# One signal of TensorE for two sparse steps, and none of its own for the dense chunks

## The edit

The window product of a sparse step now adds to `summed` only at odd steps, by two, and at the last step, by one. The windows use both halves of each of two 512-column areas, so that four steps have a window each, and TensorE waits for `added` at even steps only. VectorE makes the one-hots of two steps at every even step. The semaphore `chunk_done` is gone: whoever waited for a dense chunk waits for the sparse step in which it ends (`steps_of`). The tile parts at the edge of a block change their order, and some tiles move to a later step. GpSimd's wait at L922 is as it was, on the same semaphore.

```diff
--- before.py
+++ after.py
@@ -371,7 +371,8 @@
 
         pp = [ctx.enter_context(nc.psum_tensor(f"pp{n}", [P, 1024], f32)) for n in range(4)]
-        win = [pp[0][:, 0:512], pp[0][:, 512:1024]]
+        window_at = lambda i: pp[0][:, i // 2 % 2 * 512 + i % 2 * SW:i // 2 % 2 * 512 + (i % 2 + 1) * SW]
+        window_x = pp[0][:, 0:WIN]
         hist = pp[1][:, 512:512 + NT]
         node_ps = [pp[2], pp[3]]
 
@@ -461,8 +462,7 @@
         tab_made, TAB0 = srcf_ready, 2
         unit_hot, sliced, evicted = rel_ready, src_up, src_down
         HOT0 = SLICED0 = EVICTED0 = NQ
-        chunk_done, unit_added = w_up, rel_down
-        DONE0, ADDED0 = NQ, NQ + 1
+        unit_added, ADDED0 = rel_down, NQ + 1
         held_made, HELD0 = weighted, HALVES * NG
         top_made, rest_made, mid_made, low_made = a_act, a_dve, b_act, b_dve
         TOP0, REST0, MID0, LOW0 = 2, 9, 4, 14
@@ -634,10 +634,13 @@
                 product_ends.append(product_ends[-1] + weight_of[q])
         products_by = lambda step: sum(e * DENSE_STEPS <= step * whole_weight for e in product_ends[1:])
         last_step = lambda q: min(i for i in range(DENSE_STEPS) if products_by(i + 1) >= (q + 1) * TB * PARTS)
+        steps_of = lambda chunks_done: last_step(chunks_done - 1) + 1 if chunks_done > 0 else 0
         made_by = lambda b: chunk_of(0, b, 0) if b < BLOCKS - len(MADE_BY) else MADE_BY[b - BLOCKS]
         block_step = [0] + [last_step(made_by(b + 1)) - 1 for b in range(BLOCKS - 1)]
         tile_step = [block_step[n // TB - 1] + n % TB * (block_step[n // TB] - block_step[n // TB - 1]) // TB if n >= TB else -1
                      for n in range(TILES)]
+        freed_by = lambda b: steps_of(BANKS * (b - 1) if b < BLOCKS - 4 else BANKS * (b - 3))
+        tile_step = [max(at, freed_by(n // TB) + freed_by(n // TB) % 2 - 2) for n, at in enumerate(tile_step)]
         tiles_by = lambda step: sum(t <= step for t in tile_step) + (step >= tile_step[-1] + 1)
         FILL = EROWS // (EP * TURNS)
         FILLS = EROWS // (EP * FILL)
@@ -759,7 +762,7 @@
                 for q in range(CHUNKS):
                     b, c = chunk_at(q)
                     n = b // NB * BANKS + c
-                    sp.wait_ge(chunk_done, DONE0 + (layer - 1) * CHUNKS + max(q - (RING - 1), 0))
+                    after(sp, summed, (layer - 1) * SPARSE + steps_of(q - (RING - 1)))
                     sp.dma_start(ring[:, q % RING, 0:TB * COLS[n]], counts_of[n][b % NB]).then_inc(chunk_in[q % RING], 16)
 
             store_table(1)
@@ -1191,7 +1194,7 @@
                         act.wait_ge(unit_added, ADDED0 + (layer - 1) * NU + SLOTS * T0[BANKS])
                     else:
                         freed = BANKS * (b - 1) if b < BLOCKS - 4 else BANKS * (b - 3)
-                        act.wait_ge(chunk_done, DONE0 + (layer - 1) * CHUNKS + max(freed, 0))
+                        after(act, summed, (layer - 1) * SPARSE + steps_of(freed))
                     act.activation(x3(b, j)[:, 0, :], X[:, n % NT, :], ACT.Copy,
                                    scale=in_scale[:, layer - 1, n % NT:n % NT + 1] if layer < 3 else 1.0).then_inc(top_made, 1)
 
@@ -1200,15 +1203,17 @@
                     act.activation(x3(n // TB, n % TB)[:, 1, :], rest[:, n % 3, :], ACT.Copy).then_inc(mid_made, 1)
 
                 def hold(c):
-                    act.wait_ge(chunk_done, DONE0 + (layer - 1) * CHUNKS + chunk_of(0, NB - 1, c) + 1)
+                    act.wait_ge(summed, (layer - 1) * SPARSE + steps_of(chunk_of(0, NB - 1, c) + 1))
                     act.activation(held[c], bank[c][:, 0:COLS[c]], ACT.Copy).then_inc(held_made, 1)
 
                 for n in range(TILES + 1):
+                    if n and n % TB == 0:
+                        middle_part(n - 1)
                     if 0 <= n - HOLD_TILE < BANKS:
                         hold(n - HOLD_TILE)
                     if n < TILES:
                         top_part(n)
-                    if n:
+                    if n % TB:
                         middle_part(n - 1)
                     if layer == 1 and n % 2 == 0 and n // 2 < FILLS:
                         fill(n // 2)
@@ -1482,9 +1487,9 @@
                 m.then_inc(unit_summed, 1)
 
             def sums(layer):
-                def window(at, rs, of, chunks, width):
+                def window(to, rs, of, chunks):
                     for k in range(chunks):
-                        i = pe.matmul(win[at][:, 0:width], msg[:, rs, k, :], of[:, k, :],
+                        i = pe.matmul(to, msg[:, rs, k, :], of[:, k, :],
                                       start=(k == 0), stop=(k == chunks - 1))
                     return i
 
@@ -1501,19 +1506,20 @@
                             pe.wait_ge(unit_added, ADDED0 + (layer - 1) * NU)
                         if b == NB:
                             pe.wait_ge(held_made, HELD0 + (layer - 1) * BANKS + c + 1)
-                    i = pe.matmul(bank[c][:, 0:COLS[n]].rearrange("p (k w) -> p k w", w=PACK * w), x3(b, h)[:, part3, :],
+                    pe.matmul(bank[c][:, 0:COLS[n]].rearrange("p (k w) -> p k w", w=PACK * w), x3(b, h)[:, part3, :],
                                   ring[:, q % RING, 0:TB * COLS[n]].rearrange("p (k h w) -> p k h w", h=TB, w=PACK * w)[:, :, h, :],
                                   start=(b % NB == 0 and at == 0), stop=(b % NB == NB - 1 and at == TB * PARTS - 1))
-                    if at == TB * PARTS - 1:
-                        i.then_inc(chunk_done, 1)
 
                 for step in range(SPARSE):
                     for m in range(products_by(step), products_by(step + 1)):
                         products(m)
                     pe.wait_ge(msg_in[step % SLOTS], msg_at(layer, step))
-                    after(pe, added, (layer - 1) * SPARSE + step - 1)
+                    if step % 2 == 0:
+                        after(pe, added, (layer - 1) * SPARSE + max(step - 2, 0))
                     pe.wait_ge(hot_ready, (layer - 1) * SPARSE + step + 1)
-                    window(step % 2, step % SLOTS, hot[:, step % 3, :, :], chunks_in(step), SW).then_inc(summed, 1)
+                    i = window(window_at(step), step % SLOTS, hot[:, step % 3, :, :], chunks_in(step))
+                    if step % 2 or step == SPARSE - 1:
+                        i.then_inc(summed, step % 2 + 1)
 
                 pe.wait_ge(added, layer * SPARSE)
@@ -1525,7 +1531,7 @@
                             with pe.Fori(0, n):
                                 pe.wait_ge(x_hot, 1)
                                 pe.sem_clear(x_hot)
-                                window(0, 0, hot_x, KC, WIN).then_inc(x_sum, 1)
+                                window(window_x, 0, hot_x, KC).then_inc(x_sum, 1)
 
             sums(1)
 
@@ -2037,9 +2043,9 @@
                         j = dve.tensor_scalar(hot[:, i % 3, k, :], iota[:, WIN - SW:WIN], rel_t[:, at:at + 1], None, ALU.is_equal)
                     j.then_inc(hot_ready, 1)
 
-                def add_window(at, base, width):
-
-                    return dve.tensor_tensor(acc[:, ds(base, width)], acc[:, ds(base, width)], win[at][:, 0:width], ALU.add)
+                def add_window(of, base, width):
+
+                    return dve.tensor_tensor(acc[:, ds(base, width)], acc[:, ds(base, width)], of, ALU.add)
 
                 def rest_part(n):
                     b, j, t = n // TB, n % TB, n % NT
@@ -2058,9 +2064,11 @@
                     dve.tensor_tensor(x3(b, j)[:, 2, :], rest[:, n % 3, :], x3(b, j)[:, 1, :], ALU.subtract).then_inc(low_made, 1)
 
                 def tile_parts(n):
+                    if n % TB == 0 and n:
+                        low_part(n - 1)
                     if n < TILES:
                         rest_part(n)
-                    if 0 < n <= TILES:
+                    if n % TB:
                         low_part(n - 1)
 
                 def add_units(u0, u1, windows):
@@ -2074,7 +2082,7 @@
                         of = bank[c] if p else held[c]
                         if u == SLOTS * T0[n]:
                             if p:
-                                dve.wait_ge(chunk_done, DONE0 + (layer - 1) * CHUNKS + chunk_of(p, NB - 1, c) + 1)
+                                dve.wait_ge(summed, first_window + steps_of(chunk_of(p, NB - 1, c) + 1))
                             else:
                                 dve.wait_ge(held_made, HELD0 + (layer - 1) * BANKS + c + 1)
                         if u == u0:
@@ -2095,8 +2103,9 @@
                 make_hot(0)
                 done, made = 0, TB
                 for i in range(SPARSE):
-                    if i < SPARSE - 1:
-                        make_hot(i + 1)
+                    if i % 2 == 0:
+                        for n in range(i + 1, min(i + 3, SPARSE)):
+                            make_hot(n)
                     for n in range(made, tiles_by(i)):
                         tile_parts(n)
                     made = tiles_by(i)
@@ -2107,7 +2116,7 @@
```

(4 more changed lines are left out.)

## The computation

```python
agg = jax.ops.segment_sum(msgs, edge_dst, num_segments=n)       # layer 1, msgs = feats[edge_src] * norm
h = jax.ops.segment_sum(xs[s], d, num_segments=N)               # layer 2
agg = jax.ops.segment_sum(x[src], dst, num_segments=x.shape[0]) # layer 3
```

## Baseline

| | us |
|---|---|
| median of 3 runs (lowest to highest) | 6575.32 (6569.08 to 6586.27) |
| profiled execution | 6579.68 |
| its span | 6577.9 |
| TensorE busy | 4970.2 (76%) |
| GpSimd busy | 4211.1 (64%) |
| VectorE busy | 3658.8 (56%) |
| ScalarE busy | 2370.9 (36%) |

### Profiler output for the unedited kernel

One profiled execution on the slowest core, in us unless ns is written; L12 is line 12 of the kernel. 1 busy time (PEld: TensorE's weight loads), 2 busy tenths in 40 slices (PEclk: granted clock), 3 DMA queues, 4 the chain that ended last, 5 costly groups with the idle time before them and its releaser, 6 DMA issues. The chain is left out here.

```text
span 6577.9 us, 121958 instructions
## 1 busy us (share of the span) xinstructions
PE 4970.2 (76%) x31703; PEld 3391.8 (52%) x31704; DVE 3658.8 (56%) x13167; ACT 2370.9 (36%) x7333; POOL 4211.1 (64%) x4233
## 2 busy tenths in 40 slices
PE   1676677777777699829999833771999994999996
PEld 1445455545544488716655533661555553665555
DVE  5786677777778677753343365337334336324335
ACT  3344445556666588831111011335111112111104
POOL 0677777777777600047777766674777774777773
PEclk6898888888889899959999966995999996999998
DMA  8765566676678688779996512774666664656663
GB/s 189 166 127 129 128 136 147 151 159 164 163 164 181 165 238 238 208 228 296 279 250 203 162 40 70 195 195 142 201 199 209 200 209 137 201 197 206 205 200 92
DMA packets 984634, 1178.63 MB, mean 179 GB/s; under 512 B 226973, under 2 KB 848653, under 8 KB 984244
## 3 DMA queue, kind: packets, MB, share of 16 engines
q1 hardware_dynamic: 480450, 715.24, 39.7%
q0 software_dynamic: 132000, 264.37, 13.7%
q10 hardware_dynamic: 371794, 194.27, 11.7%
HBM read 795.90 MB, written 365.24 MB: 177 GB/s over the span
## 5 line engine op out<-in xcount | busy, mean ns | idle before, releaser
L925 POOL DMA_INDIRECT work<-table,src_t x2097 | 1998.0, 953 | 678.1 <-issue 625.2
L1504 PE MATMUL pp<-shared 128*128 128x504 bf16 (+6 forms) x9990 | 1927.4, 347 | 250.9 <-DVE shared L2058 134.3
L962 POOL DMA_INDIRECT bucket_rows<-work,idx x1564 | 1587.9, 1015 | 520.2 <-issue 453.4
L1504 PEld LDWEIGHTS pp<-shared 128*128 128x128 bf16 x9990 | 949.3, 100 | 1065.7 <-issue 148.8
L1391 PE MATMUL pp<-acc 128*128 128x130 f32 x3128 | 521.7, 319 | 341.7 <-ACT work L1105 332.3
L2042 DVE TENSOR_TENSOR acc<-acc,pp 128x80 f32 x525 | 125.0, 238 | 1123.6 <-PE pp L1487 1109.6
L1391 PEld LDWEIGHTS pp<-acc 128*128 128x128 f32 x3128 | 477.7, 224 | 441.8 <-ACT work L1105 334.4
L1487 PE MATMUL pp<-work 128*128 128x80 f32 x4194 | 565.9, 279 | 161.9 <-DMA work<-table,src_t 148.4
L1487 PEld LDWEIGHTS pp<-work 128*128 128x128 f32 x4194 | 550.8, 197 | 264.2 <-DMA work<-table,src_t 209.6
L1131 ACT ACTIVATE shared<-pp 128x490 bf16<-128x490 f32 (+11 forms) x1128 | 542.3, 555 | 194.7 <-PE pp L1435 139.1
L1200 ACT ACTIVATE shared<-shared 128x128 bf16<-128x128 f32 x555 | 168.7, 304 | 999.8 <-DVE shared L2049 626.1
(11 more groups left out here) (408 smaller groups left out, 7843.0 us busy)
## 6 DMA issues: line engine op xcount, KB each, us to landing
shared<-bucket_rows SPq DMA_DIRECT2D x220, 520.0 KB
shared<-counts SPq DMA_DIRECT2D x126, 882.0 KB
shared<-counts SPq DMA_DIRECT2D x126, 840.0 KB
acc<-rel_rows SPq DMA_DIRECT2D x391, 128.0 KB
work<-table,src_t POOLq DMA_INDIRECT x2097
expert_rows<-zeros ACTq DMA_DIRECT2D x65, 516.0 KB
shared<-counts SPq DMA_DIRECT2D x42, 798.0 KB
shared<-counts SPq DMA_DIRECT2D x42, 787.5 KB
```

The source lines that it names most:

```text
L925: pool.indirect_dma_start(out=msg[:, i % SLOTS, k, :], out_offset=None, in_=table, in_offset=bass.IndirectOffsetOnAxis(ap=src_t[:, at:at + ...
L962: pool.indirect_dma_start(out=bucket_rows, out_offset=bass.IndirectOffsetOnAxis(ap=idx[:, s, k:k + 1], axis=0), in_=rows0[:, s % 3, k, :], ...
L1504: i = pe.matmul(bank[c][:, 0:COLS[n]].rearrange("p (k w) -> p k w", w=PACK * w), x3(b, h)[:, part3, :], ring[:, q % RING, 0:TB * COLS[n]]. ...
```

## On the chip

The edit cost 1.2% of the run time.

The changed kernel took 6657.65 us (median of 6 runs, 6652.95 to 6673.49), beside 6579.43 us of the kernel before: 1.0125 times as long, 95% interval 1.011 to 1.014 (the two medians alone give 1.0119). Forecast were 6590 us, and 6575 to 6608.

The account below looks back on a forecast made before the run. The prediction took GpSimd's gathers to set the pace in layers 1 to 3. It added 5 us for late slots and 10 us for longer layer ends to 6575 us: 6590 us, 6575 to 6608 in 8 of 10 cases.

Parts of the forecast that it names:

- the gathers set the pace: Layers 1 to 3: GpSimd's gathers bound the time, in layer 3 at 1.25 us a gather, 5.0 us a step.
- signals and waits saved on TensorE: TensorE, layers 1 to 3: saving them would only let it wait longer for gathered rows; counted as nothing.
- late slots of GpSimd: Early layer 1: GpSimd refills an even step's slot one TensorE step later, about 5 us; hidden in mid layers 2 and 3.
- longer ends of the layers: VectorE adds one more window and six units after the last signal: 3.2 to 3.8 us a layer, about 10 us in three.
- TensorE's slack in layer 3: Layer 3: TensorE stood still 53.1 us waiting for gathered rows, while GpSimd's idle time put down to TensorE was 5.2 us.
- The two waits: Early layer 1: GpSimd waited for TensorE 2.78 us at step 14 and 2.13 us at step 15, as the prediction numbered them.
- The way to a clearly slower time: VectorE's late odd-step one-hots cost 0.5 us a pair, 32 pairs in each of three layers: 6638 us; any slowdown over 0.3%: 0.27.

## Afterwards

### Why the prediction was wrong

The main cause: with the dense chunks' own signal gone, SyncE waits for the end of a pair of sparse steps before it reloads a place of the ring of four count matrices. The loads start late, TensorE waits for counts, and in layer 1, where ScalarE's queue writes zeros into other tables at the same time (the zero fills), TensorE falls so far behind that GpSimd's gathers, which set the pace, have to wait for it: 70.4 us there instead of 16.6. With only this wait put back on the chunk's own end, the changed kernel took 6568.99 us, 1.0013 times the kernel before instead of 1.0125: about nine tenths of the loss, 1.12% or some 74 us, come back. With only this wait made late in the kernel before, that kernel took 1.0107 times as long.

- The step that failed: the prediction said that the gathers set the pace, that signals and waits saved on TensorE would only let it wait longer for rows, and so counted nothing there; as costs it added up late slots of GpSimd and longer ends of the layers, and no more. That the gathers set the pace was right: 1.25 us a gather, before and after. But the chunks' signal that TensorE no longer sends also released SyncE, and the later reload of the ring was left out of the sum, at nothing and without a reason. TensorE's wait for counts went from 4.0 to 55.0 us in layer 1, and from none to 31.3 and 29.3 us in layers 2 and 3.
- The prediction relied on TensorE's slack in layer 3, 53.1 us of waiting for gathered rows. This slack was real, and it covered the loss there: GpSimd waited 8.0 us for TensorE in layer 3 after the change, 5.2 before. It was read in layer 3 and taken for the whole. In layer 1 TensorE had 34.5 us of it, and needed more.
- Why layer 1: there the zero fills run while SyncE's queue loads counts. In the kernel before, the median of a layer's first 100 loads of counts took 8.6 us from issue to landing in layer 1, and 4.5 us in layer 3, which has no fills. From 2900 to 3400 us, in layer 1, the fills' queue took 41.9% of the time of the 16 DMA engines and the counts' queue 43.9%. The Trainium skill, "DMA: Bandwidth & Descriptors", section "Queues, rings and completion order", says that an engine takes turns between the queues that have work for it. The trace agrees in so far as both queues were served in the same stretch; the order of single packets is shown by no run here. With the fills written once more in layer 3, GpSimd's wait there rose from 8.0 to 69.7 us in the changed kernel, and the time to 1.0169 times that of the kernel before; the kernel before with the same fills stayed at 1.0006.
- The prediction counted about 5 us in layer 1 because GpSimd's slots come free a step later. They were not there: with the ring put back and the slots still late, GpSimd's wait for TensorE in layer 1 was 14.2 us, 16.6 before. The two waits from which it worked this out belong to steps 20 and 21 of the layer, and not to 14 and 15 as it says; the first of the two is the even one either way, so the estimate stays the same. But the late slots make the late ring dearer: with the slots alone let go at every step and the ring still late, the time was 1.0068 times the kernel before. So the price of the late slots depends on the ring, and a term for them by themselves does not give it.
- The prediction expected each layer's end to get 3.2 to 3.8 us longer, about 10 us in three, as VectorE adds one more window and its units after the last signals. That was right in kind and near in size: from the last gather to the last added unit the layers took 3.1 to 3.5 us more, 9.8 us in all. With the ring put back, what was left over was 6568.99 - 6559.35 = 9.6 us, though the interval there reaches from 0.0003 to 0.0023, some 2 to 15 us.
- The way to a clearly slower time that the prediction thought strongest was that VectorE makes one-hots late, 6638 us. The measured 6657.65 us is nearer to this than to the forecast, but by chance, as the cause was another. In layer 1 TensorE's wait for one-hots rose from 12.3 to 19.0 us, and with the ring put back it was 12.5 us, with VectorE's pairs unchanged.

What stays open: the kernel before with the ring late (1.0107) lost more than the changed kernel with the slots put back (1.0068), though both have a late ring and slots let go at every step. Something else in the change seems to give some of it back: the one-hots made two steps ahead, the fewer waits of TensorE, or the tile parts that moved. Which, was not tried.

### What to carry to other kernels

When a signal is made coarser, list everyone who waits on it, and for each how many buffers it has in hand: the ring of four lost up to a pair of steps of its lead, the six slots one step. Read the slack of an engine in each stage, and not in one that has more of it than others; here layer 1, with the fullest DMA engines, had the least slack (34.5 us, where layer 3 had 53.1) and the slowest loads (a median of 8.6 us, where layer 3 had 4.5). Giving up one waiter's own signal can cost more than all the signals saved: here it cost some 74 us, and the change without that loss was still no quicker, at 1.0013 times the kernel before.

### What the runs showed of the hardware that was not expected

The fills by themselves cost next to nothing, though from 2900 to 3400 us of the kernel before they took 41.9% of the DMA engines' time, nearly as much as the counts with 43.9%: written a second time, they left the kernel before at 1.0006 (0.9996 to 1.0016). A gather's instruction took 954 ns in layer 1 with the fills, and 952 ns in layer 3 without. What they take away is the time that a late load has left: with the fills in layer 3 of the kernel before, the median of the first 100 loads of counts went from 4.5 to 7.6 us from issue to landing. With the ring reloaded in time this stayed hidden; with it reloaded late, GpSimd waited 69.7 us for TensorE in that layer.
